# The attention product of a linear-attention kernel: three split products replaced by one plain float32 matmul

## The chip, the cores and the metric

The program runs on one NeuronCore of a Trainium2 chip. The metric is the device time of one execution in microseconds. Five engines work side by side: TensorE (PE, with its weight loads shown as PEld), VectorE (DVE), ScalarE (ACT), GpSimd (POOL) and SyncE (SP, which here only issues DMAs). They meet through semaphores.

## What is computed

6250 nodes with 256 features each are normalised, go through a graph layer (sum of 106250 edge rows by destination, then two dense layers) and, in parallel, through linear attention. The sum of both passes through a small mixture of experts. The change touches the attention alone:

```python
xn = _layernorm(x)
q = feature_map(xn @ wq + bq)     # elu(.) + 1 = min(exp(.), 1) + relu(.)
k = feature_map(xn @ wk + bk)
v = xn @ wv + bv
kv    = einsum('blhd,blhe->bhde', k, v)          # 8 heads of 32: a block-diagonal 256 x 256
k_sum = sum(k, axis=1)
qkv        = einsum('blhd,bhde->blhe', q, kv)    # the product that is changed ...
normalizer = einsum('blhd,bhd->blh', q, k_sum) + 1e-6   # ... and its denominator, in the same matmul
mix = (qkv / normalizer[..., None]) @ wo + bo
x = x + (xn + gnn(xn)) + mix
```

## The kernel before, in words

The program has three blocks, each with its own instruction streams for all engines and a barrier at its end. Nodes go in 25 pairs of tiles (pair `k` is 250 nodes, two tiles of 125).

Block 1 forms keys and values of each pair, sums the key-value matrix over all nodes in PSUM (`psA`, plain float32 matmuls, L585), and at its end makes `kvm` out of it: VectorE masks the heads (L532 to L536) into `kvf`, ScalarE copies that to a rounded high part `kvm[0]` (L377) and VectorE subtracts to get the low part `kvm[1]` (L539).

Block 2 runs the queries. Its order is written by hand: each engine has a function `step(k, kp)`, called for k = -2 to 27, in which the pieces belong to different pairs (a software pipeline). TensorE in step k does, in order: transposes of the normalised pair k+1 (L947), the query product of pair k (`psQ`, L957), half of an edge group (L183), the edge window (L205), transposes of the attention output of pair k-2 (L970), the other half of the edge group (L183), the output product of pair k-3 (`wo`, L982) and the attention product of pair k-1 (`psN`, L991). Edge work is in the steps up to k = 21 (with its last window in step 22). Edge rows come by DMA into a ring of four 1 MB slots (L154). The later part of block 2 (`step3`) runs the two dense layers of the graph part; it begins on TensorE after step 25.

For TensorE's products the kernel splits each float32 operand into a rounded high part and a rest, both of type fp32r, and adds three products (`three_products`, L75 to L77). For the queries this takes a copy on ScalarE (L718, into `qs[0]`) and a subtraction on GpSimd (L778, into `qs[1]`). GpSimd's step is: `xnb` = xn + bias (L772), x += `xnb` (L776), then the subtraction L778. VectorE in step k does: one-hot matrix for a window (L169), denominator and division of pair k-2 (L818, L820, L825), normalisation of pair k+2 (L806), low part of the transposed pair (L834), the queries `qf` = min(exp, 1) + relu (L841), low part `ats[1]` (L844), one-hot matrix of a group (L160), window sum (L217), and x += output product (L853).

Of the kernel before, what the change touches and what calls it, by code (L numbers as in the profile page):

```python
# [84 lines left out]
def _build(nc, a, out, ctx):  # L85
# [174 lines left out]
    kvm = [sb(f"kvm{i}", [128, KC, 132], F32R, attn_stack) for i in range(2)]  # L260
# [34 lines left out]
    kvf = kf_[:].rearrange("p a b n -> p (a b n)")[:, 0:KC * 132].rearrange("p (c n) -> p c n", c=KC)  # L295
# [9 lines left out]
    kv_summed, kvm_f, kvm_h, kvm_l = sem("kv_summed"), sem("kvm_f"), sem("kvm_h"), sem("kvm_l")  # L305
# [7 lines left out]
    with nc.Block() as block:  # L313
# [26 lines left out]
        def _(act):  # L340
# [35 lines left out]
            act.wait_ge(kvm_f, 2)  # L376
            act.activation(kvm[0][:], kvf, ACT.Copy).then_inc(kvm_h, 1)  # L377
# [44 lines left out]
        def _(dve):  # L422
# [109 lines left out]
            dve.tensor_tensor(kvf[:, :, 0:128], psA[:, :, 0:128], mask.unsqueeze(1).to_broadcast([128, KC, 128]),  # L532
                              ALU.mult)
            for c in range(KC):
                heads = mask.rearrange("p (h n) -> p h n", n=HD)[:, :, 0]
                last = dve.tensor_scalar(kvf[:, c, 128:132], heads, psA[:, c, 128:129], None, ALU.mult)  # L536
            last.then_inc(kvm_f, 2)
            dve.wait_ge(kvm_h, 1)
            dve.tensor_tensor(kvm[1][:], kvf, kvm[0][:].bitcast(F32), ALU.subtract).then_inc(kvm_l, 1)  # L539
# [60 lines left out]
    qf = sb("qf", [128, KC, BLK], F32, s2)  # L600
    qs = [sb(f"qs{i}", [128, 2, KC, BLK], F32R, s2) for i in range(2)]
# [10 lines left out]
    q_ps, eq_ready, rq_ready, q_ready, qh_ready, ql_ready = (  # L612
        sem(n) for n in ("q_ps", "eq_ready", "rq_ready", "q_ready", "qh_ready", "ql_ready"))
# [31 lines left out]
    ag, z, hf, hs = qs, [eq, rq], [qf[:], flat[:, 2, 0:KC * BLK].rearrange("p (c n) -> p c n", c=KC)], ats  # L645
# [24 lines left out]
    with nc.Block() as block:  # L670
# [20 lines left out]
        def _(act):  # L691
# [3 lines left out]
            def step(k, kp):  # L695
# [18 lines left out]
                if live(k):  # L714
                    act.wait_ge(q_ready, k + 1)
                    if due(k - 1):
                        act.wait_ge(att_ps, k - 1)
                    act.activation(qs[0][:, kp], qf[:], ACT.Copy).then_inc(qh_ready, 1)  # L718
# [11 lines left out]
            def step3(k, kp):  # L730
                if live(k + 1):
                    if due(k):
                        act.wait_ge(h_ps, k)
                    if isinstance(k, int) and k < 1:
                        act.wait_ge(att_ps, NB + k)
                    act.activation(ag[0][:, kp], aggT[:, :, bass.ds(BLK * (k + 1) + PAD, BLK)], ACT.Copy)\
                       .then_inc(gh_ready, 1)
# [24 lines left out]
        def _(pool):  # L762
# [4 lines left out]
            def step(k, kp):  # L767
                if live(k):
                    pool.wait_ge(xn2_ready, k + 1)
                    if due(k):  # L770
# [6 lines left out]
                    pool.wait_ge(qh_ready, k + 1)  # L777
                    pool.tensor_tensor(qs[1][:, kp], qf[:], qs[0][:, kp].bitcast(F32), ALU.subtract)\  # L778
                        .then_inc(ql_ready, 1)
# [20 lines left out]
        def _(dve):  # L800
# [11 lines left out]
            def step(k, kp):  # L812
# [23 lines left out]
                if live(k):  # L836

                    dve.wait_ge(eq_ready, k + 1)
                    if due(k):
                        dve.wait_ge(ql_ready, k)  # L840
                    dve.scalar_tensor_tensor(qf[:], eq[:], 1.0, rq[:], ALU.min, ALU.add).then_inc(q_ready, 1)  # L841
# [16 lines left out]
            def step3(k, kp):  # L858
                if live(k - 1):
# [4 lines left out]
                    if due(k - 2):  # L864
                        dve.wait_ge(hl_ready, k - 2)
                    zb = z[1 - kp][:]
# [72 lines left out]
        def _(pe):  # L939
            def step(k, kp):  # L940
# [44 lines left out]
                if live(k - 1):  # L985
                    pe.wait_ge(ql_ready, k)
                    if isinstance(k, int) and k == 1:
                        pe.wait_ge(kvm_l, 1)
                    for t in range(2):
                        for c in range(KC):  # L990
                            last = three_products(pe, psN[:, t, c, :],  # L991
                                                  [w[:, 1 - kp, c, TOK * t:TOK * t + TOK] for w in qs],
                                                  [w[:, c, :] for w in kvm], True, True)
# [455 lines left out]
```

## Time and profile before

| what | value |
|---|---|
| median of 3 runs | 924.03 us |
| lowest and highest run | 919.32 and 928.02 us |
| span of the profiled execution, first to last instruction | 926.7 us |
| mean granted TensorE clock over the span | 0.977 |
| busy share PE, PEld, DVE, ACT, POOL | 87%, 75%, 73%, 39%, 48% |
| block 1 | up to about 275 us |
| block 2, attention with edges | about 275 to 463 us |
| block 2, last attention steps | about 463 to 487 us |
| block 2, dense layers of the graph part | about 487 to 575 us |
| block 3 | from there on |

No device time of its own is given for the profiled execution; its span stands for it. Busy PE time overlaps (matmuls are pipelined and their ends are modelled), so a dense stretch is read from the starts of instructions that follow one another, not from their durations.

### The profile page before, as it was taken

How to read it: one execution, taken by the hardware profiler on the slowest of the kernel's cores; microseconds unless marked ns; L12 is line 12 of the kernel's file. 1: busy time of each engine (PE TensorE's matmuls, PEld its weight loads, DVE VectorE, ACT ScalarE, POOL GpSimd, SP SyncE). 2: the span in 40 equal slices, each digit the busy share in tenths (PEclk: the TensorE clock that was granted, in tenths of full speed). 3: DMA queues.
4: the chain of work that ended last, by engine and by line, in shares of the span. 5: the costliest groups of instructions: out<-in, count | busy, mean ns of one | idle time of the engine just before them, and what ended most of it. 6: DMA issues, size and time to landing. Idle time of an engine off the chain costs nothing. (4 is left out here: it accounts for less than half of the span.)

```text
span 926.7 us, 21372 instructions
## 1 busy us (share of the span) xinstructions
PE 805.6 (87%) x6996; PEld 693.7 (75%) x6996; DVE 676.0 (73%) x1563; ACT 361.9 (39%) x795; POOL 442.2 (48%) x836
## 2 busy tenths in 40 slices
PE   1578888888989999999999877569999999999992
PEld 0345556565666888888889777369999999999992
DVE  4765767676756888888766999556777777778774
ACT  1122222212324444444445444154555555555540
POOL 4632333333105554455456666013666666666664
PEclk9999999999999999999999999869999999999997
DMA  6998999998779776667200000030000000000001
GB/s 195 295 268 249 251 253 254 254 256 254 282 276 350 294 270 240 238 248 272 92 24 1 0 0 0 12 102 1 15 21 21 22 21 22 22 22 22 22 24 44
DMA packets 73300, 127.72 MB, mean 138 GB/s; under 512 B 3188, under 2 KB 19376, under 8 KB 73264
## 3 DMA queue, kind: packets, MB, share of 16 engines
q1 hardware_dynamic: 70968, 125.18, 42.2%
q10 hardware_dynamic: 2296, 2.09, 0.7%
q8 instruction: 20, 0.33, 0.1%
q14 instruction: 16, 0.13, 0.0%
HBM read 120.85 MB, written 6.40 MB: 137 GB/s over the span
## 5 line engine op out<-in xcount | busy, mean ns | idle before, releaser
L183 PE MATMUL ps<-ring,oh 128*32 128x256 f32 x1664 | 114.9, 396 | 51.2 <-DMA ring<-in_edge 20.8
L243 POOL TENSOR_TENSOR nw<-ny 125x2 f32<-125x2 f32 x150 | 45.6, 304 | 202.1 <-DVE ny L233 194.3
L1152 ACT ACTIVATE g<-ps,eb 128x250 f32<-128x250 f32 x200 | 82.4, 464 | 131.9 <-PE ps L77 131.8
L75 PE MATMUL ps<-xs,e 128*128 128x250 f32 x400 | 116.2, 291 | 3.4 <-DVE e L1336 2.9
L183 PEld LDWEIGHTS ps<-ring,oh 128*32 128x32 f32 x1664 | 45.4, 111 | 93.7 <-issue 67.3
L77 PE MATMUL ps<-xs,e 128*128 128x250 f32 x400 | 113.9, 285 | 0.0
L75 PE MATMUL ps<-e,gs 128*125 128x256 f32 x400 | 112.6, 282 | 0.9 <-DVE z L1283 0.9
L76 PE MATMUL ps<-xs,e 128*128 128x250 f32 x400 | 113.3, 283 | 0.0
L77 PE MATMUL ps<-e,gs 128*125 128x256 f32 x400 | 112.3, 281 | 0.0
L76 PE MATMUL ps<-e,gs 128*125 128x256 f32 x400 | 112.2, 281 | 0.0
L1313 DVE TENSOR_TENSOR gs<-g,gs 128x500 fp32r<-128x500 f32 x100 | 69.4, 695 | 27.6 <-ACT gs L1158 26.1
L361 ACT ACTIVATE ek<-kvt 125x256 f32<-125x256 f32 x50 | 20.5, 410 | 168.3 <-DVE kvt L484 168.3
L1321 DVE TENSOR_SCALAR zn<-z,mvs,ny 125x256 f32<-125x256 f32 x50 | 64.5, 1330 | 24.1 <-POOL ny L249 24.1
L75 PEld LDWEIGHTS ps<-xs,e 128*128 128x128 f32 x400 | 77.6, 194 | 4.0 <-issue 3.2
L76 PEld LDWEIGHTS ps<-xs,e 128*128 128x128 f32 x400 | 78.3, 196 | 0.0
L77 PEld LDWEIGHTS ps<-xs,e 128*128 128x128 f32 x400 | 77.5, 194 | 0.0
L75 PEld LDWEIGHTS ps<-e,gs 128*125 128x125 f32 x400 | 74.1, 185 | 1.0 <-issue 1.0
L778 POOL TENSOR_TENSOR qs<-qf,qs 128x500 fp32r<-128x500 f32 x25 | 32.5, 1298 | 88.7 <-ACT qs L718 88.7
L76 PEld LDWEIGHTS ps<-e,gs 128*125 128x125 f32 x400 | 74.4, 186 | 0.0
L77 PEld LDWEIGHTS ps<-e,gs 128*125 128x125 f32 x400 | 74.3, 186 | 0.0
L169 DVE TENSOR_TENSOR oh<-rowrel,iota 128x320 f32<-128x320 f32 x52 | 28.3, 545 | 61.8 <-DMA x<-in_x 61.5
L205 PEld LDWEIGHTS ps<-oh,rows 128*128 128x128 f32 x416 | 60.4, 191 | 13.1 <-issue 10.8
(217 smaller groups left out, 2376.5 us busy)
## 6 DMA issues: line engine op xcount, KB each, us to landing
ring<-in_edge SPq DMA_DIRECT2D x104, 1024.0 KB, 8.4
x<-in_x SPq DMA_DIRECT2D x25, 250.0 KB
out_x<-o SPq DMA_DIRECT2D x25, 250.0 KB
raw<-in_w SPq DMA_DIRECT2D x4, 512.0 KB, 4.7
kf<-in_dst_t SPq DMA_DIRECT2D x1, 416.0 KB, 5.5
wraw<-in_wk ACTq DMA_DIRECT2D x1, 256.0 KB, 4.9
wraw<-in_wv ACTq DMA_DIRECT2D x1, 256.0 KB, 8.4
wraw<-in_wq ACTq DMA_DIRECT2D x1, 256.0 KB, 5.9
```

The costliest lines, as they stand in the source:

```text
L75: pe.matmul(out, ah, bh, start=first, stop=False)
L76: pe.matmul(out, ah, bl, start=False, stop=False)
L77: return pe.matmul(out, al, bh, start=False, stop=last)
L169: dve.tensor_tensor(oh2[:, par], rowrel[:, bass.ds(2 * u, 2)].unsqueeze(2).to_broadcast([128, 2, WIN]), iota[:, 0:WIN].unsqueeze(1).to_bro ...
L183: last = pe.matmul(psR[32 * g:32 * g + 32, h, :], oh1[:, par, 8 * h + 2 * g + j, :], ring[:, 2 * par + h, g, j * D:(j + 1) * D], start=(j ...
L205: last = pe.matmul(psW[:, f, SHIFT * h:SHIFT * h + WIN], rows[:, par, h, 128 * f:128 * f + 128], oh2[:, par, h, :], start=(h == 0 and f == ...
L243: pool.tensor_tensor(w, y, y, ALU.mult).then_inc(root_step, 1)
L361: act.activation(ek[:, t, :].rearrange("p (a n) -> p a n", a=2), kvt[:, kp, t, 0:2, 0:128], ACT.Exp)
L778: pool.tensor_tensor(qs[1][:, kp], qf[:], qs[0][:, kp].bitcast(F32), ALU.subtract)\
L1152: last = act.activation(g[:, j, i, :], psF[j][:, i, :], ACT.Gelu, bias=eb1[:, c // FC, c % FC:c % FC + 1])
L1313: dve.tensor_tensor(gs[1][:, par, 2 * j:2 * j + 2, :], g[:, j], gs[0][:, par, 2 * j:2 * j + 2, :].bitcast(F32), ALU.subtract).then_inc(gl_ ...
L1321: last = dve.tensor_scalar(zn[:, t, :], z5[:, par, t, :], mvs[:, par, t, 0:1], ny[:, par, t, :], ALU.subtract, ALU.mult)
```

## The change

The two fp32r parts of `kvm` become one float32 tensor, written by VectorE directly; the queries stay float32 in `qf`, which now has two slots; the copy L718 and the subtraction L778 are gone, and TensorE waits for `q_ready` (VectorE) instead of `ql_ready` (GpSimd). The attention product is one plain float32 matmul for each tile and chunk: 4 in a step instead of 12. The buffers that the graph part shared with `qs` are now tensors of their own (`ag`), and `hf` uses both slots of `qf`.

```diff
-    kvm = [sb(f"kvm{i}", [128, KC, 132], F32R, attn_stack) for i in range(2)]
+    kvm = sb("kvm", [128, KC, 132], F32, attn_stack)
...
-            act.wait_ge(kvm_f, 2)
-            act.activation(kvm[0][:], kvf, ACT.Copy).then_inc(kvm_h, 1)
...
-            last.then_inc(kvm_f, 2)
-            dve.wait_ge(kvm_h, 1)
-            dve.tensor_tensor(kvm[1][:], kvf, kvm[0][:].bitcast(F32), ALU.subtract).then_inc(kvm_l, 1)
+            last.then_inc(kvm_ready, 1)
...
-    qf = sb("qf", [128, KC, BLK], F32, s2)
-    qs = [sb(f"qs{i}", [128, 2, KC, BLK], F32R, s2) for i in range(2)]
+    qf = sb("qf", [128, 2, KC, BLK], F32, s2)
+    ag = [sb(f"ag{i}", [128, 2, KC, BLK], F32R, s2) for i in range(2)]
...
-    ag, z, hf, hs = qs, [eq, rq], [qf[:], flat[:, 2, 0:KC * BLK].rearrange("p (c n) -> p c n", c=KC)], ats
+    z, hf, hs = [eq, rq], [qf[:, 0], qf[:, 1]], ats
...
-                if live(k):
-                    act.wait_ge(q_ready, k + 1)
-                    if due(k - 1):
-                        act.wait_ge(att_ps, k - 1)
-                    act.activation(qs[0][:, kp], qf[:], ACT.Copy).then_inc(qh_ready, 1)
...
-                    if isinstance(k, int) and k < 1:
-                        act.wait_ge(att_ps, NB + k)
...
-                    pool.wait_ge(qh_ready, k + 1)
-                    pool.tensor_tensor(qs[1][:, kp], qf[:], qs[0][:, kp].bitcast(F32), ALU.subtract)\
-                        .then_inc(ql_ready, 1)
...
-                    if due(k):
-                        dve.wait_ge(ql_ready, k)
-                    dve.scalar_tensor_tensor(qf[:], eq[:], 1.0, rq[:], ALU.min, ALU.add).then_inc(q_ready, 1)
+                    if due(k - 1):
+                        dve.wait_ge(att_ps, k - 1)
+                    dve.scalar_tensor_tensor(qf[:, kp], eq[:], 1.0, rq[:], ALU.min, ALU.add).then_inc(q_ready, 1)
...
+                    if isinstance(k, int) and k < 3:
+                        dve.wait_ge(att_ps, NB)
...
-                    pe.wait_ge(ql_ready, k)
-                    if isinstance(k, int) and k == 1:
-                        pe.wait_ge(kvm_l, 1)
+                    pe.wait_ge(q_ready, k)
                     for t in range(2):
                         for c in range(KC):
-                            last = three_products(pe, psN[:, t, c, :],
-                                                  [w[:, 1 - kp, c, TOK * t:TOK * t + TOK] for w in qs],
-                                                  [w[:, c, :] for w in kvm], True, True)
+                            last = pe.matmul(psN[:, t, c, :], qf[:, 1 - kp, c, TOK * t:TOK * t + TOK], kvm[:, c, :],
+                                             start=True, stop=True)
```

On TensorE, at the end of an unrolled step of block 2, there stood before (names are tensors, without buffer numbers):

```order
L183 MATMUL ps<-ring,oh 32x256 x8
L75 MATMUL ps<-kvm,qs 125x132
L76 MATMUL ps<-kvm,qs 125x132
L77 MATMUL ps<-kvm,qs 125x132
L75 MATMUL ps<-kvm,qs 125x132
L76 MATMUL ps<-kvm,qs 125x132
L77 MATMUL ps<-kvm,qs 125x132
L75 MATMUL ps<-kvm,qs 125x132
L76 MATMUL ps<-kvm,qs 125x132
L77 MATMUL ps<-kvm,qs 125x132
L75 MATMUL ps<-kvm,qs 125x132
L76 MATMUL ps<-kvm,qs 125x132
```

and now, at the same place, with the transposes and the first query product behind it:

```order
L183 MATMUL ps<-ring,oh 32x256 x8
L975 MATMUL ps<-kvm,qf 125x132 x4
L933 MATMUL ps<-ident,xn 128x125 x4
L75 MATMUL ps<-xt,wq 128x250
L76 MATMUL ps<-xt,wq 128x250
L77 MATMUL ps<-xt,wq 128x250
```

Twelve matmuls became four at the same place; nothing else on TensorE changed its position.

## Rows read from the trace of the kernel before

**Rows 1.** Windows of block 2: us, then busy us (instructions) of each engine, clock, DMA.

```profile
303.43:463.50 160.07, 160.07 (x1599) 132.41 (x1598) 130.01 (x248) 71.60 (x153) 84.22 (x60) 1.00 0.63 234
463.50:487.00 23.50, 20.99 (x167) 20.38 (x166) 15.68 (x36) 11.33 (x24) 11.59 (x10) 0.93 0.07 24
```

**Rows 2.** Waits, 283 to 462 us: total us, times, longest.

```profile
POOL qs L778 <- ACT qs L718: 82.0, 22, 4.0
```

**Rows 3.** Waits of the DMA queue, 300 to 460 us.

```profile
SPq L154 <- PE ps L183: 121.0, 35, 5.3
```

**Rows 4.** Timeline of TensorE over one step of block 2: start us, duration us, instruction.

```profile
361.15 0.22 PE L75 MATMUL ps<-kvm,qs 128*125 128x132 f32 x1
...
362.42 0.61 PE L947 MATMUL ps<-ident,xn 125*128 125x125 f32 x4
...
364.34 1.07 PE L183 MATMUL ps<-ring,oh 128*32 128x256 f32 x16
365.34 1.35 PE L205 MATMUL ps<-oh,rows 128*128 128x160 f32 x8
366.53 0.59 PE L970 MATMUL ps<-ident,at 125*128 125x125 f32 x4
367.05 1.07 PE L183 MATMUL ps<-ring,oh 128*32 128x256 f32 x16
368.05 0.38 PE L75 MATMUL ps<-wo,ats 128*125 128x256 f32 x1
...
369.56 0.23 PE L75 MATMUL ps<-kvm,qs 128*125 128x132 f32 x1
```

**Rows 5.** Timeline of TensorE in block 1, around the plain key-value matmuls.

```profile
243.01 1.25 PE L205 MATMUL ps<-oh,rows 128*128 128x160 f32 x8
244.10 1.06 PE L585 MATMUL ps<-kvt,kf 125*128 125x130 f32 x8
244.99 0.59 PE L552 MATMUL ps<-ident,xn 125*128 125x125 f32 x4
```

**Rows 6.** Timeline of VectorE over the same step.

```profile
366.11 0.68 DVE L841 SCALAR_TENSOR_TENSOR qf<-eq,rq 128x500 f32<-128x500 f32 x1
367.86 0.68 DVE L844 TENSOR_TENSOR ats<-ps,ats 128x500 fp32r<-128x500 f32 x1 [1.06 <-ACT ats L713]
368.45 1.77 DVE L160 TENSOR_TENSOR oh<-rel,iota 128x512 f32<-128x512 f32 x1
...
372.15 0.76 DVE L825 TENSOR_TENSOR at<-ps,rden 125x256 f32<-125x256 f32 x2
```

**Rows 7.** Timeline of GpSimd over the same step.

```profile
368.41 1.27 POOL L778 TENSOR_TENSOR qs<-qf,qs 128x500 fp32r<-128x500 f32 x1 [3.94 <-ACT qs L718]
```

**Rows 8.** Timeline at the barrier between blocks 1 and 2.

```profile
274.63 0.43 DVE L539 TENSOR_TENSOR kvm<-kf,kvm 128x264 fp32r<-128x264 f32 x1 [0.49 <-ACT kvm L377]
...
275.55 1.07 PE L183 MATMUL ps<-ring,oh 128*32 128x256 f32 x16 [2.14 <-PEq L313]
...
276.55 2.07 PE L205 MATMUL ps<-oh,rows 128*128 128x160 f32 x8
...
280.41 0.65 PE L947 MATMUL ps<-ident,xn 125*128 125x125 f32 x4
```

**Rows 9.** Windows: behind the barrier, and in block 1 (columns as in Rows 1).

```profile
276.50:278.50 2.00, 2.00 (x12) 1.67 (x8) 0.64 (x2) 0.00 (x0) 0.00 (x0) 0.63 0.88 266
60.00:68.00 8.00, 6.45 (x51) 4.53 (x44) 4.87 (x18) 0.27 (x1) 1.14 (x5) 1.00 0.86 251
```

**Rows 10.** Timeline of TensorE in block 1, a wait of 1.55 us.

```profile
67.15 1.16 PE L585 MATMUL ps<-kvt,kf 125*128 125x130 f32 x8 [1.55 <-DVE kf L477]
```

**Rows 11.** Timeline of the last attention steps, VectorE and TensorE.

```profile
477.86 1.11 DVE L841 SCALAR_TENSOR_TENSOR qf<-eq,rq 128x500 f32<-128x500 f32 x1 [1.68 <-ACT rq L707]
...
481.54 0.86 PE L970 MATMUL ps<-ident,at 125*128 125x125 f32 x4 [1.99 <-DVE at L825]
...
486.94 0.38 PE L75 MATMUL ps<-qs,wq 128*128 128x250 f32 x1 [0.52 <-DVE xt L857]
```

More of the change, by code:

```diff
@@ L294, in _build @@
     mask = rk_[:, 0, 0:128]
-    kvf = kf_[:].rearrange("p a b n -> p (a b n)")[:, 0:KC * 132].rearrange("p (c n) -> p c n", c=KC)
     w_in = [sem("w_in_kv"), sem("w_in_qo"), sem("b_in")]
@@ L304, in _build @@
     kv_ps, kvt_ready, ek_ready, kf_ready = (sem(n) for n in ("kv_ps", "kvt_ready", "ek_ready", "kf_ready"))
-    kv_summed, kvm_f, kvm_h, kvm_l = sem("kv_summed"), sem("kvm_f"), sem("kvm_h"), sem("kvm_l")
+    kv_summed, kvm_ready = sem("kv_summed"), sem("kvm_ready")
     psT = bank(2)[:, 0:2 * BLK].rearrange("p (c n) -> p c n", c=KC)
@@ L531, in _ @@
             dve.wait_ge(mask_ready, 5)
-            dve.tensor_tensor(kvf[:, :, 0:128], psA[:, :, 0:128], mask.unsqueeze(1).to_broadcast([128, KC, 128]),
+            dve.tensor_tensor(kvm[:, :, 0:128], psA[:, :, 0:128], mask.unsqueeze(1).to_broadcast([128, KC, 128]),
                               ALU.mult)
@@ L535, in _ @@
                 heads = mask.rearrange("p (h n) -> p h n", n=HD)[:, :, 0]
-                last = dve.tensor_scalar(kvf[:, c, 128:132], heads, psA[:, c, 128:129], None, ALU.mult)
-            last.then_inc(kvm_f, 2)
-            dve.wait_ge(kvm_h, 1)
-            dve.tensor_tensor(kvm[1][:], kvf, kvm[0][:].bitcast(F32), ALU.subtract).then_inc(kvm_l, 1)
+                last = dve.tensor_scalar(kvm[:, c, 128:132], heads, psA[:, c, 128:129], None, ALU.mult)
+            last.then_inc(kvm_ready, 1)
         @block.tensor
@@ L611, in _build @@
     xn2_ready, xt2_ps, xh2_ready, xl2_ready = (sem(n) for n in ("xn2_ready", "xt2_ps", "xh2_ready", "xl2_ready"))
-    q_ps, eq_ready, rq_ready, q_ready, qh_ready, ql_ready = (
-        sem(n) for n in ("q_ps", "eq_ready", "rq_ready", "q_ready", "qh_ready", "ql_ready"))
+    q_ps, eq_ready, rq_ready, q_ready = (sem(n) for n in ("q_ps", "eq_ready", "rq_ready", "q_ready"))
     att_ps, den_ready, rden_ready, at_ready, at_t, ah_ready, al_ready = (
```

## The prediction, made before the result was known

> **What bounds the kernel now.** I read the windows first, then the waits, then the timeline of each engine over one step, since the change lies in one stage and the shares of the whole span say little about it. In the attention steps with edges TensorE is busy for all of 160.07 us at the full clock, while VectorE is busy for 130.01 us, ScalarE for 71.60 and GpSimd for 84.22 [rows 1]. The list of waits of this stretch has no wait of TensorE's matmuls at all; its longest entry is GpSimd's subtraction L778 waiting 82.0 us for ScalarE, 22 times [rows 2]. Busy time of overlapping matmuls proves nothing alone, so I follow the starts through one step [rows 4]: attention product 361.15 to 362.42 (1.27 us), transposes and query product to 364.34 (1.92), edge half 1.00, window 1.19, transposes 0.52, edge half 1.00, output product 1.51, and the next attention product starts at 369.56. These add to 8.41 us, which is the whole period. The reader is to see that nothing is left over: each group starts where the stream of the one before ends. The period repeats from step to step (transposes L947 start at 303.43 and, 19 steps later, at 463.50: 8.42 us each, the ends of the first window of [rows 1]). So TensorE's own stream sets the pace here, and time taken out of it should come back once per step, as long as no other engine's loop is longer than the new period.
>
> **The attention product.** Removed: 12 fp32r matmuls of 132 columns, 1.27 us a step [rows 4]. Added: 4 plain float32 matmuls with 132 columns. The trace of before has nearly the same operation in block 1: L585, 4 plain float32 matmuls of 130 columns. The profile shows them as x8, two records for each matmul, and from their first start to the next group's is 244.10 to 244.99, 0.89 us for 8 records or 0.111 each [rows 5]. Scaled by columns (132/130) that is 0.90 at most. The window L205 with 160 columns takes 1.09 us for its 8 records, 0.136 each [rows 5], so records of plain matmuls do grow with columns in this range, and 0.90 is the end to take rather than 0.89. By the records' rate alone, the old product is 12 at about 0.11, 1.32 us, and the new one 8 at 0.111, 0.89: a gain of 0.43; by the distances of the starts it is 1.27 less 0.89, 0.38. I take 0.41 a step, with 0.38 and 0.43 as bounds. The number of changes between fp32r and plain matmuls stays the same: before, the stream turned plain behind the attention product (L947), now it turns plain ahead of it, and turns back at the same query product.
>
> Attention products at the pace of TensorE: the 19 within the first window of [rows 1] and the two ahead of it, 21 of the 25. So the dense steps give **21 x 0.41 = 8.6 us**, from 8.0 to 9.0.
>
> Against this speaks a rule. The Trainium skill, page "FP8 and Floating Point Precision", section "TensorE Precision Notes", says that true FP32 takes four passes through the array, high and low part of each operand against each other, where the split here makes three products. Taken by number of passes, that would make the new product longer than the old one. The trace agrees with a cost that is less than four split products: it shows 0.89 us where four at the split's 0.11 would be 1.76, so my sum goes by the row; the other reading is a rival below.
>
> **The last four products** (463.50 to 487) are not all paced by TensorE. Here no group of instructions repeats, so each is followed in the timeline. The first gains nothing: the transposes L970 behind it start when VectorE's division ends. The second moves the query product and with it the chain ScalarE, VectorE, L970 by 0.4. In the third, at 477.86, `qf` takes 1.11 us instead of 0.68 while GpSimd still works on its adds, and `qf`, two more VectorE steps and the division lead straight to the late L970 at 481.54 [rows 11]; with GpSimd no longer held back by the subtraction its adds are over by then, which is worth 0.4. The fourth gains nothing, because `step3` at 486.94 waits for VectorE [rows 11]. Sum **0.8 us**, between 0 and 1.7 (four times 0.43).
>
> **The barrier.** Block 1 ends with VectorE's subtraction L539, from 274.63 to 275.06, which had waited 0.49 for ScalarE's copy L377 [rows 8]. TensorE starts block 2 at 275.55 after a wait of 2.14, so it has been done since 273.4. VectorE's last multiply thus ends at 274.63 less 0.49, 274.14, so **0.9 us** (275.06 less 274.14) go from the barrier wait; what is next late is the same multiply, which stays.
>
> Behind the barrier the clock matters. The window at 276.5 has a granted clock of 0.63 on the mean, where its two levels would be 1.00 (2.4 GHz) and 0.50 (1.2 GHz) [rows 9]; the engine had been idle for 2.14 us just before [rows 8]. L205, which takes 1.35 us in a step, takes 2.07 there [rows 4, 8], and the edge half behind it likewise. From L205 at 276.55 to the next transposes at 280.41 is 3.86 us; in a later step the same two groups take 1.19 + 1.00 plus a tenth. So the low clock costs 1.6 us. With the shorter chain TensorE idles 1.2 us instead. In block 1 it idles 1.55 us before 67.15 [rows 10] and the window around it shows 1.00 [rows 9]. I therefore expect no fall here: **1.6 us** more, bounds 0 and 1.6. This is the least certain term. Nothing else holds TensorE there: each later edge half waits for ScalarE's copy of the row sums, which follows TensorE's own work.
>
> **What leaves other engines.** ScalarE's copy L718 (0.61 us a step) and GpSimd's L778 (1.27 us a step, [rows 7]) lie beside TensorE's stream and cost nothing now, so I count them at nothing. But L778 held back GpSimd's two adds (L772, L776, some 1.3 us each), queued behind it and waiting in turn 3.94 us a step for ScalarE. They will now run right behind VectorE's normalisation, beside `qf` at 366.11 instead of beside L160 at 368.45. L160 takes 1.77 us today, starting with L778 at 368.41 and ending 0.5 us after it; `qf` takes 0.68 alone and 1.11 beside an add [rows 6, 7, 11]. So `qf` should stretch to about 1.4 and L160 shrink to about 1.1. `qf` has 1.06 us of idle time behind it (the wait for `ats`), which is its cover; the price if that cover is gone is below. The Trainium skill, page "SBUF — State Buffer", section "Who interferes with whom", describes the mechanism: VectorE with two SBUF inputs and GpSimd reading SBUF take turns, and the one that comes second waits in full; the row of L160 agrees, with 1.77.
>
> VectorE's new wait ahead of `qf`, for `att_ps` k-1, costs nothing: the division in the same step has already waited for the same count. TensorE's wait for `q_ready` is nearer to VectorE than the old one by a copy and a subtraction, and `qf` is ready at 366.8 for a product that starts at 369.56. The next loop in length is TensorE's L970, `ats`, L160, division, L970: the division ends at 372.15 + 0.76 = 372.9 and L970 follows about 2 us later (366.53 + 8.42 = 374.95) [rows 4, 6], so 0.4 a step fits. The edge DMA is hidden: SyncE waits for free slots 121.0 of 160 us [rows 3].
>
> **Sum.** 8.6 + 0.8 + 0.9 + 1.6 = 11.9 us. Against the profiled span that is 926.7 to 914.8. The span is 2.7 us above the median of the runs, 0.3%, inside their spread of 8.7; taken from the median it gives **912.1 us**, 1.3% faster.
>
> **Rivals.**
> 1. The clock behind the barrier falls all the same: 11.9 less 1.6, so 913.7. For it: the two idle stretches of about 2 us in block 2, 2.14 and 1.99, are both followed by a low clock [rows 1, 8, 9, 11]; against: 1.55 us was not.
> 2. Four passes at the price of a split product: 16 x 0.11 = 1.76 us instead of 1.27, over 25 steps +12.3, less 2.5 at the barrier: 933.8, slower. It needs 132 columns of these operands to act otherwise than 130 in block 1; the page named above is for it, [rows 5] against.
> 3. VectorE becomes the bound, the other way to a slower kernel: GpSimd's two adds, set free, hit `qf` and L160 both in full, 1.3 each. VectorE is busy 130.01/160.07 of 8.42, 6.8 us; with 2.6 more and today's 1.1 off, 8.3; with the wait for `ats` of 1.06 still in the row, 9.4. It decides from 8.42 upwards, and costs up to 21 x 1.0 = 21 us: some 942. Against it: the adds follow one another, so the second meets L160 only with its end.
> 4. The dense stream is only apparently dense, and another loop paces the steps at 8.42: only the barrier's 2.5 and nothing more, 921.5. For it: the period is extremely regular; against: the sum of [rows 4] without a remainder.
>
> **Chances.** Forecast 0.57, rival 1 0.27, rival 2 0.05, rival 3 0.03, rival 4 0.08. A median of three runs here moves by some 3 us. The range takes in rivals 1 and 4 and the low ends of the terms at one end, the high ends and the scatter at the other: 906 to 921. About 1% is what a measurement of this kernel tells from no change; 914.8 is that line. The first two cases lie below it with about 0.75 of their 0.84 each, a little less for rival 1: 0.62 faster. The remaining 0.22 with rival 4 is 0.30 within 1%. Rivals 2 and 3 are 0.08 slower.
>
> **What the changed profile would show.** L975 as x8 in 0.89 us to the next L933; L933 to L933 in 8.0 us (8.42 before); the idle time of TensorE at the barrier 1.2 us and the clock behind it 1.00; `qf` about 1.4 and L160 about 1.1 us; no TensorE waits in the stage. If the period is 8.0 but the whole is not 11 us shorter, the loss is in the last steps or behind the barrier. If L975 needs more than 1.27 us, rival 2 is true; if TensorE waits for VectorE at L970 (now L956), rival 3.

## The result, and the profile after

| | before | after |
|---|---|---|
| median of 13 runs each | 922.87 us (919.17 to 928.02) | 916.10 us (912.19 to 921.13) |
| ratio, 95% interval | 1 | 0.9917 (0.9899 to 0.9936) |
| profiled span | 926.7 us | 914.3 us |

The changed kernel is 0.8% faster: 7.7 us by the ratio, with an interval of 5.9 to 9.3. The two profiled spans differ by 12.4 us, but a span scatters too: two further profiles of the unchanged kernel before gave 919.1 and 919.4, two of the changed one 909.2 and 915.6. So I cut each trace into stages and compare stage by stage. Block 1 ends at the barrier; "start" runs from the first edge matmul of block 2 to the fifth group of transposes; "dense" is the 19 steps behind that; "last" runs to the first matmul of the graph part. Every number is a difference of starts on TensorE's timeline.

| us | begin of block 2 | barrier wait | start | dense (a step) | last | rest |
|---|---|---|---|---|---|---|
| before | 275.55 | 2.14 | 27.88 | 160.07 (8.42) | 23.44 | 439.76 |
| before, second profile | 270.22 | 2.14 | 27.29 | 160.07 | 22.28 | 439.24 |
| before, third profile | 269.02 | 2.14 | 27.81 | 160.07 | 22.86 | 439.64 |
| after | 271.19 | 1.22 | 29.11 | 153.21 (8.06) | 22.55 | 438.24 |
| after, second profile | 268.41 | 1.22 | 29.23 | 153.21 | 22.57 | 435.78 |
| after, third profile | 271.10 | 1.22 | 29.74 | 153.21 | 22.56 | 438.99 |

The barrier wait and the dense stage are the same to 0.01 us in all three profiles of a kernel. The begin of block 2 moves by 6.5 and 2.8 us between profiles of one and the same kernel, the rest by 0.5 and 3.2; that is where most of the scatter of the whole comes from.

Windows of the changed kernel, the dense and the last stage; they answer to [rows 1] (columns as there).

```profile
300.30:453.51 153.21, 153.21 (x1522) 125.56 (x1521) 113.83 (x248) 63.14 (x133) 50.36 (x38) 1.00 0.70 243
453.51:476.06 22.55, 17.91 (x150) 17.16 (x149) 17.71 (x36) 9.58 (x21) 7.38 (x6) 1.00 0.08 25
```

TensorE is still busy for the whole dense stage, VectorE only 113.83 of 153.21. GpSimd has fallen from 84.22 to 50.36. The stage is shorter by 6.86 us.

Timeline of TensorE over one step of the changed kernel; it answers to [rows 4].

```profile
362.39 0.38 PE L75 MATMUL ps<-wo,ats 128*125 128x256 f32 x1
...
363.92 1.06 PE L975 MATMUL ps<-kvm,qf 128*125 128x132 f32 x8
364.81 0.59 PE L933 MATMUL ps<-ident,xn 125*128 125x125 f32 x4
...
370.45 0.39 PE L75 MATMUL ps<-wo,ats 128*125 128x256 f32 x1
...
371.98 1.06 PE L975 MATMUL ps<-kvm,qf 128*125 128x132 f32 x8
```

The new product takes 0.89 us (363.92 to 364.81), to the hundredth the 0.89 of L585 in block 1 [rows 5], where the old one took 1.27 [rows 4]. The output product ahead of it went from 1.51 to 1.53 (362.39 to 363.92). Together that is 0.38 less 0.02, and the period is 8.06.

Groups by line and form in the dense stage of the changed kernel: busy us, mean ns of one, idle before and its releaser.

```profile
L759 POOL TENSOR_TENSOR xnb<-xn,b_out 125x512 f32<-125x512 f32 x18 | 23.2, 1288 | 83.4 <-DVE xn L790 83.4
L763 POOL TENSOR_TENSOR x<-x,xnb 125x512 f32 x14 | 21.0, 1501 | 2.8 <-POOL xnb L759 2.8
L825 DVE SCALAR_TENSOR_TENSOR qf<-eq,rq 128x500 f32<-128x500 f32 x19 | 14.1, 744 | 12.5 <-ACT rq L701 12.5
L160 DVE TENSOR_TENSOR oh<-rel,iota 128x512 f32<-128x512 f32 x19 | 13.7, 722 | 0.0
```

GpSimd now waits for VectorE's normalisation and not for ScalarE's copy. L160 fell to a mean of 0.72 (1.60 in the same stage of the kernel before, 1.77 in the one row of [rows 6]), and `qf` did not stretch to the 1.4 I forecast: its mean is 0.74. The first add L759 is nearly over when `qf`, which waits for `rq`, starts (in most steps 0.1 to 0.2 us later it ends); the second, L763, starts behind `qf`'s start, and it is this add that takes longer, 1.50 on the mean.

Timeline at the start of block 2 in the changed kernel; the first rows answer to [rows 8].

```profile
271.19 1.07 PE L183 MATMUL ps<-ring,oh 128*32 128x256 f32 x16 [1.22 <-PEq L312]
272.19 1.35 PE L205 MATMUL ps<-oh,rows 128*128 128x160 f32 x8
274.48 0.65 PE L933 MATMUL ps<-ident,xn 125*128 125x125 f32 x4
...
279.33 0.74 POOL L751 TENSOR_TENSOR b_out<-b_out 125x256 f32<-125x256 f32 x1 [10.97 <-DMA b_out<-in_gnn_b]
280.15 1.30 POOL L759 TENSOR_TENSOR xnb<-xn,b_out 125x512 f32<-125x512 f32 x1
281.53 1.27 POOL L763 TENSOR_TENSOR x<-x,xnb 125x512 f32<-125x512 f32 x1
...
282.90 2.82 DVE L790 TENSOR_SCALAR xn<-x,mv,rstd 125x256 f32<-125x256 f32 x2 [4.18 <-POOL x L763]
282.94 1.29 POOL L759 TENSOR_TENSOR xnb<-xn,b_out 125x512 f32<-125x512 f32 x1
284.31 1.27 POOL L763 TENSOR_TENSOR x<-x,xnb 125x512 f32<-125x512 f32 x1
285.65 0.67 DVE L818 TENSOR_TENSOR xt<-ps,xt 128x500 fp32r<-128x500 f32 x1
...
286.46 0.62 PE L933 MATMUL ps<-ident,xn 125*128 125x125 f32 x4 [1.64 <-DVE xt L818]
...
287.56 1.77 DVE L160 TENSOR_TENSOR oh<-rel,iota 128x512 f32<-128x512 f32 x1
...
289.38 1.07 PE L183 MATMUL ps<-ring,oh 128*32 128x256 f32 x16 [0.91 <-DVE oh L160]
```

The barrier wait is 1.22, and L205 behind it takes 1.35, not 2.07 as in [rows 8]. But 15 to 18 us behind the barrier TensorE waits for 1.64 and 0.91 us in places where the forecast had no wait. The stage is longer than before, by 1.70 on the mean of three profiles (29.36 against 27.66), although two of its products are shorter.

The same place in the second profile of the kernel before, VectorE and GpSimd:

```profile
281.16 0.74 DVE L806 TENSOR_SCALAR xn<-x,mv,rstd 125x256 f32<-125x256 f32 x2 [3.41 <-POOL x L776]
...
283.80 1.26 POOL L778 TENSOR_TENSOR qs<-qf,qs 128x500 fp32r<-128x500 f32 x1 [2.75 <-ACT qs L718]
```

There the normalisation takes 0.74. GpSimd stands in the wait for ScalarE's copy meanwhile, and so keeps its next adds back; the subtraction that the change removes had done that too. The bias sum L751, on which all of GpSimd's adds depend, comes late in both kernels, 8.1 us behind the barrier in the changed one (279.33 less 271.19) and 7.3 in this profile of before, and the pairs that have piled up by then are added in a row. In the changed kernel they run without a gap right beside L790, which takes 2.82. Behind L790 stand L818 and L160 on VectorE, and behind these TensorE.

The Trainium skill, page "SBUF — State Buffer", section "Who interferes with whom", counts `tensor_scalar` among the operations that can take the port pair shared with GpSimd, one of the two then blocking in full. The trace agrees with 2.82 us against 0.74.

Timeline of the last steps of the changed kernel, GpSimd, VectorE, TensorE; it answers to [rows 11].

```profile
451.26 0.36 POOL L776 IOTA ring<- 128x250 f32 x1 [16.52 <-PE ps L183]
...
454.88 2.30 DVE L790 TENSOR_SCALAR xn<-x,mv,rstd 125x256 f32<-125x256 f32 x2
...
457.69 1.41 DVE L825 SCALAR_TENSOR_TENSOR qf<-eq,rq 128x500 f32<-128x500 f32 x1
...
462.79 0.65 PE L956 MATMUL ps<-ident,at 125*128 125x125 f32 x4 [1.62 <-DVE at L809]
...
468.76 0.68 DVE L825 SCALAR_TENSOR_TENSOR qf<-eq,rq 128x500 f32<-128x500 f32 x1 [1.71 <-ACT rq L701]
...
471.83 0.65 PE L956 MATMUL ps<-ident,at 125*128 125x125 f32 x4 [1.76 <-DVE at L809]
...
476.06 0.39 PE L75 MATMUL ps<-ag,wq 128*128 128x250 f32 x1 [1.26 <-DVE xt L841]
```

GpSimd writes a table into a slot of the edge ring here (L776), for which TensorE must have read the last edges. It waits for that 16.52 us, then works off three pairs' adds in a row, and these hit L790 (2.30) and `qf` (1.41). TensorE now has two waits for the transposes of the attention output. The one of 1.76 is the old one of 1.99, at the same pair (the fourth such group of the stage). The one of 1.62 is new: it stands at the second group, which in the kernel before follows without a wait. The second profile of before, at that group:

```profile
465.56 0.65 PE L970 MATMUL ps<-ident,at 125*128 125x125 f32 x4
```

### The profile page after: what moved, and what is told of

The parts are those of the page before. It is cut to its first block and busy times, and to the rows that moved or that the text cites. A ratio compares the mean times of both kernels' runs of the same rounds, so it can differ in the third digit from the quotient of the medians.

```text
span 914.3 us, 21104 instructions
## 1 busy us (share of the span) xinstructions
PE 795.0 (87%) x6896; PEld 682.8 (75%) x6896; DVE 666.4 (73%) x1562; ACT 350.4 (38%) x769; POOL 405.6 (44%) x811
## 5 line engine op out<-in xcount | busy, mean ns | idle before, releaser
L75 PE MATMUL ps<-xs,e 128*128 128x250 f32 x400 | 114.8, 287 | 4.4 <-DVE e L1319 3.0
L77 PE MATMUL ps<-xs,e 128*128 128x250 f32 x400 | 112.6, 282 | 0.0
L76 PE MATMUL ps<-xs,e 128*128 128x250 f32 x400 | 112.1, 280 | 0.0
L75 PEld LDWEIGHTS ps<-xs,e 128*128 128x128 f32 x400 | 76.3, 191 | 4.9 <-issue 3.3
L76 PEld LDWEIGHTS ps<-xs,e 128*128 128x128 f32 x400 | 77.0, 192 | 0.0
L77 PEld LDWEIGHTS ps<-xs,e 128*128 128x128 f32 x400 | 76.2, 191 | 0.0
L759 POOL TENSOR_TENSOR xnb<-xn,b_out 125x512 f32<-125x512 f32 x25 | 32.3, 1291 | 89.8 <-DVE xn L790 89.5
L205 PEld LDWEIGHTS ps<-oh,rows 128*128 128x128 f32 x416 | 60.8, 192 | 13.3 <-issue 10.7
L205 PE MATMUL ps<-oh,rows 128*128 128x160 f32 x416 | 68.7, 309 | 0.0
```

Of the source, the lines that this page charges most:

```text
L75: pe.matmul(out, ah, bh, start=first, stop=False)
L76: pe.matmul(out, ah, bl, start=False, stop=False)
L77: return pe.matmul(out, al, bh, start=False, stop=last)
L205: last = pe.matmul(psW[:, f, SHIFT * h:SHIFT * h + WIN], rows[:, par, h, 128 * f:128 * f + 128], oh2[:, par, h, :], start=(h == 0 and f == ...
L759: pool.tensor_tensor(xnb[:], xn[:, kp], b_out[:].unsqueeze(1).to_broadcast([TOK, 2, D]), ALU.add)\
```

## The experiments

Four profiles are of the unchanged kernels. They show what varies by itself, which no single pair of profiles can.

> The kernel before, unchanged, profiled once more. Theory F (TensorE's clock falls at the two idle stretches of 2 us in some executions only, not by rule): at least one of the two stretches, behind the barrier or in the last attention steps, shows 1.00 in this or the next profile, and is then 1.3 to 1.6 us shorter than in the first profile. Rival (2 us of idle time always bring the low clock in this kernel): both stretches show it in both profiles. Steps 8.42 us in any case.

> The kernel before once more, as the run ahead of it. With a full clock behind the barrier, the late biases would be seen to hold TensorE here too, if they do: then the stretch from the first edge matmul of block 2 to the fifth transposes is over 26.3 us, which it takes with early biases.

> The changed kernel, unchanged, profiled once more. Theory A: the stretch from the first edge matmul of block 2 to the fifth transposes again 28.5 to 29.5 us with waits behind the late biases, steps 8.06, last attention steps 22.5. The whole may differ by some 3 us, all of it in block 1 and behind the graph part. Rival: the stretch varies by more than 1.5 us from one execution to the next, so that its 29.11 says little.

> The changed kernel once more, with the same expectation as the run ahead of it.

Measured: 920.87, 921.20, 911.03 and 917.38 us; the stages stand in the table above. What matters is the clock behind the barrier. Timeline and windows of the second profile of before:

```profile
270.22 1.07 PE L183 MATMUL ps<-ring,oh 128*32 128x256 f32 x16 [2.14 <-PEq L313]
```

```profile
270.22:272.22 2.00, 2.00 (x23) 1.47 (x24) 1.59 (x4) 0.00 (x0) 0.00 (x0) 1.00 1.03 392
272.22:274.22 2.00, 1.93 (x23) 0.95 (x21) 1.61 (x4) 0.58 (x2) 0.00 (x0) 1.00 0.71 163
```

It is the same wait of 2.14 us as in [rows 8], and the granted clock stays at 1.00. The third profile is alike there, but in its last steps the clock does fall, behind the same 2.00 us of waiting that left the second profile's clock alone. Third profile of before:

```profile
474.95 0.65 PE L970 MATMUL ps<-ident,at 125*128 125x125 f32 x4 [2.00 <-DVE at L825]
```

```profile
476.00:478.00 2.00, 2.00 (x12) 2.00 (x11) 0.86 (x2) 0.73 (x2) 1.16 (x1) 0.50 0.00 0
```

Second profile of before, the same place:

```profile
475.63 0.65 PE L970 MATMUL ps<-ident,at 125*128 125x125 f32 x4 [2.00 <-DVE at L825]
```

```profile
475.00:477.00 2.00, 1.37 (x12) 1.38 (x13) 0.64 (x3) 0.69 (x2) 0.04 (x1) 1.00 0.01 4
```

So an idle time of 2.0 to 2.1 us is followed by the low clock in some executions and not in others of the same kernel. The low clock behind the barrier in [rows 9] belonged to that execution. Shorter waits can have it too. Third profile of the changed kernel, at the wait that its first profile has as 1.64 us, with a clock of 1.00 behind it:

```profile
286.45 0.82 PE L933 MATMUL ps<-ident,xn 125*128 125x125 f32 x4 [1.63 <-DVE xt L818]
```

```profile
287.00:289.00 2.00, 2.00 (x12) 2.00 (x11) 2.00 (x2) 0.59 (x1) 1.68 (x2) 0.50 1.04 385
```

Its start is 29.74, where the two profiles at full clock have 29.11 and 29.23. And even where the clock did fall behind the barrier, little of the loss was left at the end of the stage. To the first transposes L947 the first profile of before takes 4.86 us and the second 3.29, a difference of 1.57; to the fifth it is 27.88 against 27.29, and 27.81 in the third, which had the full clock. The expected 1.3 to 1.6 us less did not come at that place, and nearly in the last steps (22.28 against 23.44).

**Which part of the change gives the shorter step.** The first experiment brings the three products back, without the preparations: queries and `kvm` are written once as fp32r, and all three products read these same tensors, so that the low parts are left out (`qf` becomes fp32r, and `hf` gets buffers elsewhere; these lines are not shown).

```diff
-    kvm = sb("kvm", [128, KC, 132], F32, attn_stack)
+    kvm = sb("kvm", [128, KC, 132], F32R, attn_stack)
...
-                            last = pe.matmul(psN[:, t, c, :], qf[:, 1 - kp, c, TOK * t:TOK * t + TOK], kvm[:, c, :],
-                                             start=True, stop=True)
+                            qr, kr = qf[:, 1 - kp, c, TOK * t:TOK * t + TOK], kvm[:, c, :]
+                            last = three_products(pe, psN[:, t, c, :], (qr, qr), (kr, kr), True, True)
```

> The changed kernel with the three fp32r products put back (12 matmuls a step), but without the copy on ScalarE and the subtraction on GpSimd: queries and kvm are written once as fp32r by VectorE, and each of the three products reads these same high parts, so the low parts are left out (numerator and denominator both come out three times as large, which cancels). hf's two buffers lie elsewhere. Theory A (the step is paced by TensorE's own stream, so only the product's length counts): the step is 8.42 us again as in the kernel before, the whole about 922 us. Rival B (the gain came from the two removed preparations on ScalarE and GpSimd and the contention they made): the step stays at 8.07 us and the whole at about 916 us.

Measured: 925.41 us, 1.0029 of before (1.0005 to 1.0053), a little slower than the kernel before. Timeline of TensorE over its product:

```profile
371.05 0.22 PE L75 MATMUL ps<-kvm,qf 128*125 128x132 f32 x1
...
372.31 0.61 PE L934 MATMUL ps<-ident,xn 125*128 125x125 f32 x4
```

The product takes 1.26 us again and a step 8.44 (160.44 for 19), with no preparation anywhere. The barrier wait is 1.22 and the start 30.58, so the longer start does not come from the plain product.

The second does the opposite: the plain product, and ScalarE's copy and GpSimd's subtraction still done, with TensorE waiting for them.

```diff
+                    act.wait_ge(q_ready, k + 1)
...
+                    act.activation(ag[0][:, kp], qf[:, kp], ACT.Copy).then_inc(qh_ready, 1)
...
+                    pool.wait_ge(qh_ready, k + 1)
+                    pool.tensor_tensor(ag[1][:, kp], qf[:, kp], ag[0][:, kp].bitcast(F32), ALU.subtract)\
+                        .then_inc(ql_ready, 1)
...
-                    pe.wait_ge(q_ready, k)
+                    pe.wait_ge(ql_ready, k)
```

> The changed kernel with the copy on ScalarE and the subtraction on GpSimd put back as dead work (their results are not read), and TensorE waiting for the subtraction as before; the product stays plain. Theory A: step 8.07 us, whole within 2 us of the changed kernel's 916.1. Rival B: step back to 8.42 us, whole about 922 us. Beside this it shows what GpSimd running ahead is worth: with the subtraction in the row GpSimd's adds are late again, so the 1.62 us wait of the transposes L956 in the last attention steps should go or shrink; A expects 0 to 2 us faster from that alone, and 0 to 1 us slower from a later qf.

Measured: 915.11 us, 0.9925 of before (0.9894 to 0.9956). The step is 8.08 (153.43 for 19). Timeline of VectorE at the start, and of TensorE in the last steps:

```profile
284.10 0.73 DVE L801 TENSOR_SCALAR xn<-x,mv,rstd 125x256 f32<-125x256 f32 x2 [4.08 <-POOL x L771]
...
460.69 0.65 PE L967 MATMUL ps<-ident,at 125*128 125x125 f32 x4 [0.32 <-DVE at L820]
```

With the subtraction back, the normalisation takes 0.73, the start is 26.77 instead of 29.36, and the last steps are 21.75 instead of 22.56. The dense gain is the product's but for 0.01 us a step; and leaving the preparation out costs time at both ends of the stage. On the whole, though, that kernel is level with the changed one: the 3.4 us of these two stages are not seen in its time, and the runs do not say where they went.

**What makes the start longer.** If the pile of adds behind the late biases does it, loading them in block 1 must take it away. The two loads and their tensors move from block 2 into block 1, beside the load of `wo`:

```diff
+                    act.dma_start(b_out[:], bcast(a["bo"])).then_inc(b2_in, 16)
+                    act.dma_start(b_out2[:], bcast(a["gnn_b2"])).then_inc(b2_in, 16)
...
-            act.dma_start(b_out[:], bcast(a["bo"])).then_inc(b2_in, 16)
-            act.dma_start(b_out2[:], bcast(a["gnn_b2"])).then_inc(b2_in, 16)
```

> The changed kernel with the two output biases loaded in block 1 (beside wq and wo) instead of at the start of block 2. In the changed kernel GpSimd's first add waits for them until 8.3 us after the barrier, VectorE's normalisation waits 4.18 us behind it and TensorE 1.64 and 0.91 us behind that. Theory A (the bias transfers, late behind the edge ring in a full DMA queue, are what gave the barrier's gain back): from the first edge matmul of block 2 to the fifth transposes L933 29.1 us becomes 26 to 27, the whole 2 to 3 us shorter, about 913.5. Rival C (the edge transfers themselves are the limit of this start, the DMA being at 390 GB/s): the waits move to the ring, the stretch stays above 28.3, the whole within 1 us of 916.1.

Measured: 914.63 us, 0.9917 (0.9888 to 0.9946). The start is 25.56. All waits of TensorE from the barrier to 297 us, but for one of 0.2 that both kernels have:

```profile
PE ps L183 <- PEq L315: 1.2, 1, 1.2
```

The same list of the changed kernel, to 300.3 us:

```profile
PE ps L933 <- DVE xt L818: 1.6, 1, 1.6
PE ps L183 <- PEq L312: 1.2, 1, 1.2
PE ps L183 <- DVE oh L160: 0.9, 1, 0.9
PE ps L183 <- DMA ring<-in_edge: 0.8, 2, 0.4
```

Waits of 1.6, 0.9 and 0.8 are gone, 3.3 of the 3.5 us by which the stage is shorter than in that profile (25.56 against 29.11). The mechanism is shown; that it saves so much of the whole is not, since the ratio is that of the changed kernel.

The same edit on the kernel before:

> The kernel before, with nothing changed but the two output biases loaded in block 1. Theory A (in the kernel before, the late biases were hidden behind TensorE's low clock after the barrier and a dense stream behind it, so the change laid them bare): the stretch from the first edge matmul of block 2 to the fifth transposes stays at 27.9 us, within 0.5, and the whole within 1.5 us of before. Rival (the biases cost the same in both kernels): that stretch falls by 2 us or more, and the whole with it, to about 919.5.

Measured: 923.93 us, 1.0016 (0.9994 to 1.0038). Start 26.30 against 27.29 to 27.88, between what the theory (27.9, within 0.5) and the rival (2 us or more) had: the late biases cost the kernel before something too, 1.0 to 1.6 us, but no whole time shows it. Against its 27.66 the changed kernel loses 1.70; with early biases on both sides it gains 0.74, about two products of 0.38.

**The last steps.** Here the wait ahead of GpSimd's table was the suspect, so the table is written two pairs later:

```diff
-            run_steps(pool, step, -2, 4, 7, 22)
+            run_steps(pool, step, -2, 4, 7, 24)
...
-            for k in range(22, NB):
-                step(k, k % 2)
+            step(24, 0)
```

> The changed kernel with GpSimd's wait for the last edge group (ahead of the iota L776) moved behind its adds for pairs 22 and 23; in the changed kernel GpSimd has run ahead, stands 16.5 us in that wait and then does the last three pairs' adds at once, beside VectorE's normalisation and qf. Theory A (this wait makes the last attention steps late): the 1.62 us wait of L956 goes, from the L933 ahead of the last steps to step3 22.55 us becomes about 21, the whole about 914.5. Rival D (something later, VectorE's copies of the graph weights or the clock, takes it up): the wait goes, the stretch stays within 0.4 us of 22.55, the whole at 916.

Measured: 917.20 us, 0.9930 (0.9904 to 0.9955); the last steps take 22.34, 0.2 less. Timeline of VectorE and TensorE:

```profile
456.49 1.75 DVE L824 SCALAR_TENSOR_TENSOR qf<-eq,rq 128x500 f32<-128x500 f32 x1 [0.93 <-ACT rq L701]
...
461.94 0.65 PE L955 MATMUL ps<-ident,at 125*128 125x125 f32 x4 [1.39 <-DVE at L808]
```

The wait ahead of the table is down from 16.52 to 0.39 and the adds run one pair at a time, yet the late transposes stay (1.39 instead of 1.62): the second of the pair's two adds, L763, starts at 456.43, just ahead of `qf`, which now takes 1.75. My theory, that the long wait was the cause, fell in this form. One add that starts just ahead of `qf` is enough to delay the chain.

So the next one makes GpSimd wait for `qf` ahead of the adds, on top of the early biases:

```diff
                     if due(k):
                         pool.wait_ge(x_xn, k)
+                        pool.wait_ge(q_ready, k)
```

> The changed kernel with the biases loaded in block 1 and GpSimd's two adds of pair k held back until VectorE has made qf of pair k-1, so that they fall behind qf and not beside it. Theory A: the start of block 2 as in the run with early biases (25.6 us to the fifth transposes, 29.1 in the changed kernel), steps of 8.07 us, qf at 0.68 in the last attention steps, TensorE's wait at the first of them 0.3 us instead of 1.6, these steps 21.2 us instead of 22.55; sum 916.1 less 3.5 less 1.3, about 911.5. Rival (held back, the adds hit the one-hot matrices and become late for the normalisation): steps over 8.07 or waits of the normalisation, the whole at 914 or more.

Measured: 912.12 us, 0.9870 (0.9846 to 0.9895), the fastest of all. Timeline of TensorE in its last steps:

```profile
462.66 0.65 PE L956 MATMUL ps<-ident,at 125*128 125x125 f32 x4 [0.33 <-DVE at L809]
```

The wait is 0.33 and the last steps take 21.26, the start 25.57, a step 8.06. By the stages it is 3.8 us better than the changed kernel at the start and 1.3 at the end. The end is the adds' doing and not the biases': with early biases alone the last steps take 22.57.

**The barrier.** The chain of copy and subtraction comes back behind the ready `kvm`, on tensors that nobody reads:

```diff
+            act.wait_ge(kvm_ready, 1)
+            act.activation(kvx[0][:], kvm[:], ACT.Copy).then_inc(kvx_h, 1)
...
+            dve.wait_ge(kvx_h, 1)
+            dve.tensor_tensor(kvx[1][:], kvm[:], kvx[0][:].bitcast(F32), ALU.subtract).then_inc(kvm_ready, 1)
```

> The changed kernel with ScalarE's copy and VectorE's subtraction put back at the end of block 1, as dead work on spare tiles. Theory A (the barrier waits for this chain): TensorE's wait at the barrier is 2.14 us again instead of 1.22, and the clock behind it falls below 1.00 as in the kernel before; but TensorE then waits less for VectorE and the late biases, so the low clock is largely hidden and the whole is 0.5 to 1.5 us over the changed kernel's 916. Rival (the idle time at the barrier does not decide the clock): the wait is 2.14 and the clock stays 1.00 in the 5 us behind it.

Measured: 916.57 us, 0.9925 (0.9900 to 0.9950). The barrier wait is 2.14 again. Windows behind it:

```profile
268.78:270.78 2.00, 2.00 (x23) 1.47 (x24) 1.59 (x4) 0.00 (x0) 0.00 (x0) 1.00 1.02 393
270.78:272.78 2.00, 1.93 (x23) 0.94 (x21) 1.61 (x4) 0.58 (x2) 0.00 (x0) 1.00 0.58 164
```

The start is 29.93. Again 2.14 us of waiting and a full clock. Of the five profiles with that wait (three of before, before with early biases, this one) one showed the low clock behind it. By TensorE's wait the chain is worth its 0.92 us, and no clock comes on top; the whole time, level with the changed kernel's, is too coarse to show 0.92.

**Where plain stops paying.** The output product is next in the stream, 12 split matmuls with 256 columns. Done plainly (its low parts are left out of the product, while their preparation stays):

```diff
-                            last = three_products(pe, psM[:, t, :], [w[:, 1 - kp, c, TOK * t:TOK * t + TOK] for w in ats],
-                                                  [w[:, c, :] for w in wo], c == 0, c == KC - 1)
+                            last = pe.matmul(psM[:, t, :], ats[0][:, 1 - kp, c, TOK * t:TOK * t + TOK].bitcast(F32),
+                                             wo[0][:, c, :].bitcast(F32), start=(c == 0), stop=(c == KC - 1))
```

> The changed kernel with the output product (wo, 256 columns) made plain as well: 4 plain float32 matmuls instead of 12 fp32r ones, reading the high parts alone as float32, so the low parts are left out; the work that makes them stays. Theory A (a record of a plain matmul grows with its columns, 0.111 us at 130 and 0.136 at 160, while a split product of 250 columns takes 0.118): 8 records of 256 columns take 8 x 0.218 = 1.74 us against 1.53 for the twelve, the step goes from 8.07 to about 8.28, the whole to about 920.5. Rival E (plain is cheaper by the number of records, 8 against 12, whatever the columns): about 1.0 us, step 7.6, the whole about 906.

Measured: 924.42 us, 0.9998 (0.9975 to 1.0020). Timeline of TensorE:

```profile
365.40 1.99 PE L968 MATMUL ps<-wo,ats 128*125 128x256 f32 x8
367.23 1.06 PE L975 MATMUL ps<-kvm,qf 128*125 128x132 f32 x8
368.13 0.59 PE L933 MATMUL ps<-ident,xn 125*128 125x125 f32 x4
```

The product takes 1.83 us instead of 1.53, a step 8.36, and the whole is back at the level of before; the dense stage has lost 5.7 us of that (158.91 against 153.21). The same edit, on the same engine in the same step, is a gain at 132 columns and a loss at 256.

## Why the prediction was right or wrong

The time of 912.1 us stood against 916.1; the range held it. The forecast gain of 11.9 us is 7.7 (5.9 to 9.3) by the ratio, so the sum was too high by 4 us, and that the time lay in the range is owed to its width. Term by term, by means of three profiles on each side:

| term | forecast us | stages show |
|---|---|---|
| dense steps | 8.6 (21 times 0.41) | 6.86 for 19 steps, 0.36 each |
| last products | 0.8 | 0.30 (22.86 to 22.56) |
| barrier chain | 0.9 | 0.92 |
| clock behind the barrier | 1.6 | none of its own (what it cost lies in the start) |
| start of block 2 | nothing beyond its two products | a loss of 1.70 |
| sum | 11.9 | 6.4 |

**The product.** The step that reads 0.89 from L585 in block 1 was right to the hundredth. The reader should note where it was sought: an operation of nearly the same shape in another part of the same trace. I then took the middle between two ways of pricing the old product, 1.27 by starts and 1.32 by rate; the starts were right (0.38), and the output product ahead gave 0.02 back. That makes 0.36 against the 0.41 of the sum, below my lower bound of 0.38. Rival 2, four passes at the price of four split products, and rival 4, a stage only apparently dense, are both excluded: the two one-sided experiments give 8.44 and 8.08.

**The clock.** "The low clock costs 1.6 us. With the shorter chain TensorE idles 1.2 us instead": this step failed. From two falls in one profile I made a rule on the length of the idle time. In the other profiles 2.14 us of idle time are followed by a full clock in four of four, while a wait of 1.63 us in a profile of the changed kernel is followed by the low one. And the price was read too near to the fall: the 1.6 us are there at the first transposes (1.57), but at the fifth, behind the late biases, 0.1 to 0.6 of them are left. What decides whether the clock falls stays open; my rival 1 asked whether the clock falls after as well, where the question should have been whether it usually falls before.

**"Nothing else holds TensorE there."** This step failed too, and costs more. I had followed TensorE's first edge halves and no further, and had looked at GpSimd's adds only in a settled step. [rows 7] say that GpSimd stands 3.94 us in a wait that the change removes. I asked what the adds would meet at steady state, `qf` and L160, and not what they would meet where several pairs of them are owed: at the start, where the biases are late, and at the end, behind the table. There they meet L790, which was in no term and no rival, and at the end `qf` as well.

**The adds at steady state.** `qf` at 1.4 and L160 at 1.1 was wrong in the harmless direction: 0.74 and 0.72. L160 did get shorter, by 0.9 on the mean, but the first add was nearly over when `qf` began, and beside `qf` it was the second add that took longer. Rival 3 needed both adds to hit in full and has no ground; its mechanism is real, though, in the stages that I did not apply it to.

**The last products.** Where the prediction looked, it was right in kind. GpSimd's adds are over by the third product, `qf` at 468.76 takes 0.68 instead of the 1.11 of [rows 11], and the wait of 1.99 has become 1.76. What failed is that nothing else changes there: two groups earlier the adds beside L790 and `qf` make a new wait of 1.62. Between the second profile of before and the changed kernel, both at full clock, the distance from the first to the second transposes of the attention output grows from 5.07 to 6.36, which costs 1.29, and the next two shrink from 4.76 to 4.31 and from 5.31 to 4.73, which gives 1.03. At full clock there is thus no gain here (22.28 against 22.55); the 0.30 of the table comes from falls of the clock in the other two profiles of before. With the adds behind `qf` the stage takes 21.26, 1.02 less than 22.28, near the 0.8 of the forecast.

**The whole.** The stages' means give 6.4, the ratio 7.7 with 5.9 as its lower end; they agree. The misses in sum: 1.7 in the start, 1.6 for the clock, 1.0 in the dense steps' rate (21 times 0.05), 0.5 in the last steps, and 0.7 for the two early products that I counted as dense, whose gain the loss of 1.7 in the start is already net of. That is 5.5, the difference of 11.9 and 6.4.

## What to carry to other kernels

A stage that TensorE fills without a gap gives back what its instructions save, and their price is best read from the same form elsewhere in the trace, as differences of starts. Before counting an instruction of another engine at nothing, ask what its wait was holding back, above all at the first and the last steps, where work has piled up: a removed wait can set free a row of adds onto the engine that leads the chain. Take a second profile of the kernel before, before a slow clock in one of them becomes a term of a sum.

## What the runs showed of the hardware

**Price of a plain float32 matmul.** In the trace it is two records, and each took 0.111 us with 132 columns, 0.136 with 160 [rows 5] and 0.229 with 256 (1.83 for eight). Between 160 and 256 it goes with the columns: 0.093 us for 96 of them, 0.97 ns each. A split product took 0.105 to 0.11 at 132 (1.26 or 1.27 for twelve) and 0.128 at 256 (1.53 for twelve, with the change of form at its end), so it grows by about a fifth while its columns nearly double. Three split products against one plain one, for one tile and chunk: 0.32 against 0.22 at 132, 0.38 against 0.46 at 256; the two meet somewhere between. I had not expected that the price of the short split product does not follow its columns. What holds it was not tried; its weight loads start at the same distances in the trace (0.11 us), which speaks for them and shows nothing.

The Trainium skill, page "FP8 and Floating Point Precision", section "TensorE Precision Notes", gives true FP32 four passes. An estimate from it, four times 132 columns at one column per period of 2.4 GHz (the level of a granted clock of 1.00), is 0.22 us, and the trace agrees with 0.89 for four; at 256 columns the same estimate gives 0.43 against a measured 0.46. What I called a rule against the change is right; wrong was to price a pass like a split product.

**Small loads behind large ones.** The two bias loads are issued at the barrier, when edge transfers fill the DMA engines at 390 GB/s (a share of 1.02), and GpSimd gets to the sum 6 to 9 us later (8.1 in the changed kernel). No queue was changed; only the moment of issue had to be.

**VectorE beside GpSimd.** Beside GpSimd's adds, L790 (`tensor_scalar` over two tiles) took 2.82 instead of 0.73 to 0.74, and `qf` (`scalar_tensor_tensor`) 1.41 and 1.75 instead of 0.68; beside the subtraction of the kernel before, L160 took 1.77 instead of 0.68. The GpSimd instructions that lay over them took 1.27 to 1.31 us all the while. In the dense steps of the changed kernel, where `qf` had started before the second add, it was the add that took longer, 1.50. In the dense steps of the kernel before, the loss on L160 cost TensorE nothing; the loss on L790 at the start of block 2 held it for 1.64 us.
